# Expert rows of a sparse layer added into three rows of a token by the scatter itself, in place of six rows kept apart

### What is the reference?

```python
scores = jax.nn.sigmoid(x_flat @ w_gate)
_, topk_idx = jax.lax.top_k(scores, TOPK)                  # TOPK = 6
w = jnp.take_along_axis(scores, topk_idx, axis=-1)
w = w / w.sum(-1, keepdims=True) * ROUTE_SCALE
...                                                        # pos: place of a token in its expert, CAP = 128
x_disp = jnp.zeros((E, CAP, C), x.dtype).at[flat_e, pos].set(x_flat[token_ids], mode='drop')
up = jnp.einsum('ecd,edh->ech', x_disp, w_up)
g_r, v_r = jnp.split(up, 2, axis=-1)
h_r = jax.nn.silu(g_r) * v_r
out_r = jnp.einsum('ech,ehd->ecd', h_r, w_down)
y_ts = jnp.where(valid[:, None], out_r[flat_e, pos_c], 0.0)
routed = (y_ts.reshape(N, TOPK, C) * w[:, :, None]).sum(axis=1)
return (shared + routed).reshape(B, T, C)                  # then _layernorm(x + this)
```

### Which lines change?

`routed` gets three rows for each token, and 384 spare rows ahead of them. Expert n scatters with an add into row n mod 3 of the token. A token meets an expert once at most, so rows of one scatter are distinct; two scatters into the same third are kept apart by a wait for the earlier one of that third to land (semaphores `s_row`). Empty slots, whose rows are zero, go to a spare row of their partition. The waits on the row buffers `gy` are restated through the new semaphores. The zeros written into `routed` at the start and the fetch at the end become smaller; the fetched blocks go to other places, so that only the last waits for the dense experts. TensorE adds all three rows, both tiles of a block in one matmul of 512 columns; GpSimd's `e_half` and VectorE's second add are gone.

```diff
-NOWHERE = 1 << 20
+SUMS = 3
...
-        parts = wex[:, 0:ET, :].rearrange("p (n t a) w -> p n t (a w)", n=4, t=LT)
-        in_gx = gx.rearrange("p x e r -> p (x e r)")[:, 0:LT * TOPK * D].rearrange("p (t w) -> p t w", t=LT)
-        in_gy = gy.rearrange("p y e d -> p (y e d)").rearrange("p (t w) -> p t w", t=LT)
-        in_xT = x3T[:, :, 0:TOPK * D]
-        back = [in_gx, in_gy, in_xT, parts[:, 0], parts[:, 1], parts[:, 2], parts[:, 3]]
+        in_gx, in_gy = ([buffer[:, n * LT * SUMS * D:(n + 1) * LT * SUMS * D].rearrange("p (t w) -> p t w", t=LT)
+                         for n in range(2)] for buffer in (gx.rearrange("p x e r -> p (x e r)"),
+                                                           gy.rearrange("p y e d -> p (y e d)")))
+        back = [in_gx[0], in_gx[1], in_gy[0], in_gy[1], x3T[:, :, 0:SUMS * D], x3T[:, :, SUMS * D:2 * SUMS * D],
+                wex[:, 0:LT, :]]
...
-        routed = nc.dram_tensor("routed", (TOK * TOPK, D), F32, kind="Internal").ap()
+        routed = nc.dram_tensor("routed", ((P + TOK) * SUMS, D), F32, kind="Internal").ap()
...
-        s_gy = [sem(f"s_gy{n}") for n in range(YBUF)]
+        s_row = [sem(f"s_row{n}") for n in range(SUMS)]
...
+        def scattered(eng, groups):
+
+            for n in range(SUMS):
+                eng.wait_ge(s_row[n], 16 * len(range(n, groups * EPT, SUMS)))
...
-                         zero[:, 0:D].unsqueeze(1).broadcast_to([P, TOK * TOPK // P, D])).then_inc(s_zero, 16)
+                         zero[:, 0:D].unsqueeze(1).broadcast_to([P, (P + TOK) * SUMS // P, D])).then_inc(s_zero, 16)
...
-            for n in range(YBUF):
-                sp.wait_ge(s_gy[n], 16 * EPT * len(range(n, GROUPS, YBUF)))
+            scattered(sp, GROUPS)
             sp.wait_ge(S["g_tr"], 2 * GROUPS)
             sp.wait_ge(S["g_mt"], 4 * GROUPS)
             at(sp, "h_up", ROUNDS - 1, 1, 1)
             for b in range(DENSE):
-                if b >= 3:
-                    sp.wait_ge(S["q_dn"], 4 * (b - 2))
-                rows = routed[b * L * TOPK:(b + 1) * L * TOPK, :].rearrange("(t p k) d -> p t (k d)", p=P, k=TOPK)
+                if b == DENSE - 1:
+                    sp.wait_ge(S["q_dn"], LT)
+                rows = routed[(P + b * L) * SUMS:(P + (b + 1) * L) * SUMS, :].rearrange("(t p k) d -> p t (k d)", p=P, k=SUMS)
                 sp.dma_start(back[b], rows).then_inc(s_back[b], 16)
...
                 if j >= YBUF:
-                    act.wait_ge(s_gy[j % YBUF], 16 * EPT * (j // YBUF))
+                    scattered(act, j - YBUF + 1)
...
-                for t in range(LT):
-                    n = b * LT + t
-                    if n >= 4:
-                        pe.wait_ge(S["e_sum"], n - 3)
-                    sums = bank[n % 4][:, 0:D]
-                    if b == DENSE - 1:
-                        mm(sums, hshared[:, n * P:(n + 1) * P], wex[0:HS, ET, 2 * D:3 * D], start=True, stop=False)
-                    if t == 0:
-                        pe.wait_ge(s_back[b], 16)
-                    for k in range(TOPK // 2):
-                        last = mm(sums, ident, back[b][:, t, k * D:(k + 1) * D],
-                                  start=k == 0 and b < DENSE - 1, stop=k == TOPK // 2 - 1)
-                    last.then_inc(S["e_pe"], 1)
+                if b >= 4:
+                    pe.wait_ge(S["e_acc"], b - 2)
+                if b == DENSE - 1:
+                    for t in range(LT):
+                        n = b * LT + t
+                        mm(halves(bank[b % 4])[:, t, :], hshared[:, n * P:(n + 1) * P], wex[0:HS, ET, 2 * D:3 * D],
+                           start=t == 0, stop=False, skip_group_check=True)
+                pe.wait_ge(s_back[b], 16)
+                for k in range(SUMS):
+                    last = mm(bank[b % 4][:, :], ident, back[b][:, :, k * D:(k + 1) * D],
+                              start=k == 0 and b < DENSE - 1, stop=k == SUMS - 1, skip_group_check=True)
+                last.then_inc(S["e_pe"], 1)
...
-                V.tensor_scalar(where[:, j, :], gate_dest[:, j, :, 1], float(NOWHERE), None, ALU.add)\
+                V.scalar_tensor_tensor(out=where[:, j, :], in0=gate_dest[:, j, :, 1], scalar=spare_row[:, 0:1],
+                                       in1=which_sum[:, j * EPT:(j + 1) * EPT], op0=ALU.max, op1=ALU.add)\
                     .then_inc(S["g_mt"], 1)
...
-                    for t in range(LT):
-                        n = b * LT + t
-                        dve.wait_ge(S["e_pe"], n + 1)
-                        V.tensor_tensor(lnE_in[:, s % 2, t, :], bank[n % 4][:, 0:D], xtok[:, n, :], ALU.add)\
-                            .then_inc(S["e_sum"], 1)
-                    dve.wait_ge(S["e_sum"], (b + 1) * LT)
-                    at(dve, "e_half", b, 1, 1)
-                    V.tensor_tensor(total, total, half[:, b % 2, :, :], ALU.add).then_inc(S["e_acc"], 1)
+                    dve.wait_ge(S["e_pe"], b + 1)
+                    V.tensor_tensor(total, halves(bank[b % 4]), xtok[:, tiles(b), :], ALU.add).then_inc(S["e_acc"], 1)
...
-            Gp.memset(dests_step[:, :, :], float(L * TOPK))
+            Gp.memset(dests_step[:, :, :], float(L * SUMS))
             Gp.iota(slot_int[:, :], pattern=[[-CAP, E]], base=NSLOT, channel_multiplier=0)
             Gp.iota(own_int[:, :], pattern=[[-CAP, E]], base=NSLOT, channel_multiplier=-1)
-            Gp.iota(dest_int[:, :], pattern=[[P * TOPK, LT], [1, TOPK]], base=-L * TOPK - NOWHERE,
-                    channel_multiplier=TOPK).then_inc(i_ids, 1)
+            Gp.iota(spare_int[:, :], pattern=[[0, 1]], base=0, channel_multiplier=SUMS)
+            Gp.iota(sum_int[:, :], pattern=[[0, E // SUMS + 1], [1, SUMS]], base=0, channel_multiplier=0)
+            Gp.iota(dest_int[:, :], pattern=[[P * SUMS, LT], [0, TOPK]], base=(P - L) * SUMS,
+                    channel_multiplier=SUMS).then_inc(i_ids, 1)
...
                 for i in range(EPT):
+                    n = j * EPT + i
+                    if n >= SUMS:
+                        pool.wait_ge(s_row[n % SUMS], 16 * (n // SUMS))
                     Gp.indirect_dma_start(
                         out=routed, out_offset=bass.IndirectOffsetOnAxis(ap=where[:, j, i:i + 1], axis=0),
-                        in_=gy[:, j % YBUF, i, :], in_offset=None, bounds_check=TOK * TOPK - 1, oob_is_err=False)\
-                        .then_inc(s_gy[j % YBUF], 16)
+                        in_=gy[:, j % YBUF, i, :], in_offset=None, compute_op=ALU.add).then_inc(s_row[n % SUMS], 16)
...
-            def e_half(b):
-
-                pool.wait_ge(s_back[b], 16)
-                if b >= 2:
-                    pool.wait_ge(S["e_acc"], b)
-                k = TOPK // 2
-                rows = [back[b][:, :, n * D:(n + 1) * D] for n in range(k, TOPK)]
-                Gp.tensor_tensor(out=half[:, b % 2, :, :], in0=rows[0], in1=rows[1], op=ALU.add)\
-                    .then_inc(S["e_p"], 1)
-                at(pool, "e_p", b, 1, 1)
-                Gp.tensor_tensor(out=half[:, b % 2, :, :], in0=half[:, b % 2, :, :], in1=rows[2], op=ALU.add)\
-                    .then_inc(S["e_half"], 1)
...
-            e_power(0)
-            for b in range(DENSE):
-                e_half(b)
-                if b:
-                    e_power(b)
-            e_power(NB - 1)
+            for s in range(NB):
+                e_power(s)
```

More of the change, by code:

```diff
@@ L109, in mixed_kernel @@
         own = keep_sb("own", [P, E])
+        spare_row = keep_sb("spare_row", [P, 1])
+        which_sum = keep_sb("which_sum", [P, (E // SUMS + 1) * SUMS])
         rms_both = keep_sb("rms", [P, 2, LT])
@@ L159, in mixed_kernel @@
             x3s[:, 1, 0:LT * TOPK].bitcast(I32)
+        spare_int, sum_int = x3s[:, 1, E:E + 1].bitcast(I32), x3s[:, 1, 2 * E:2 * E + (E // SUMS + 1) * SUMS].bitcast(I32)
         wqv_sb = sb("wqv_sb", [P, DT, QV])
@@ L232, in mixed_kernel @@
         wide = d_sb("wide", [P, 2, LT, P])
-        half = d_sb("half", [P, 2, LT, D])
         lnE, lnE_in = d_sb("lnE", [P, 2, LT, D]), d_sb("lnE_in", [P, 2, LT, D])
@@ L270, in mixed_kernel @@
                    k_mm k_add c_gates q_wide q_up q_gt q_th q_g q_v q_h q_dn
-                   e_pe e_half e_p e_sum e_acc e_st e_var e_pow e_rstd e_ln""".split()
+                   e_pe e_acc e_st e_var e_pow e_rstd e_ln""".split()
         S = {n: sem(n) for n in names}
@@ L1519, in g_rows @@
                 if j >= YBUF:
-                    dve.wait_ge(s_gy[j % YBUF], 16 * EPT * (j // YBUF))
+                    scattered(dve, j - YBUF + 1)
                 for i in (2, 3):
@@ L1635, in _ @@
             Gp.tensor_copy(own[:, :], own_int[:, :])
+            Gp.tensor_copy(spare_row[:, :], spare_int[:, :])
+            Gp.tensor_copy(which_sum[:, :], sum_int[:, :])
             Gp.tensor_copy(dests[:, :, :].rearrange("p t k -> p (t k)"), dest_int[:, :]).then_inc(i_ids, 1)
```

### Where does the old version spend its time?

How to read it: one execution, slowest core, us unless ns; L and a number is a source line. 1 busy time by engine, 2 the same in 40 slices (tenths; PEclk the granted TensorE clock), 3 DMA queues, 4 the chain that set the end, 5 groups by cost and what they waited for, 6 DMA issues and landing times.

```text
span 648.8 us, 11062 instructions
## 1 busy us (share of the span) xinstructions
PE 547.0 (84%) x3658; PEld 405.9 (63%) x3658; DVE 436.8 (67%) x1380; ACT 250.7 (39%) x498; POOL 297.6 (46%) x360
## 2 busy tenths in 40 slices
PE   4646987999989998999989999968769799999773
PEld 2335766757856865865866775754524578887551
DVE  3867554847786886886797787654664765554495
ACT  2503403533543542552651553334234555553000
POOL 1152003203402762671672482483664466777393
PEclk9857988999999999999999999989879999999797
DMA  8999970000000020030020011010572665622892
GB/s 328 390 289 315 387 267 0 2 1 2 1 2 0 22 85 1 0 105 0 0 84 19 0 58 36 1 46 25 202 271 78 216 184 196 198 95 104 332 418 68
DMA packets 45143, 78.30 MB, mean 121 GB/s; under 512 B 3941, under 2 KB 35467, under 8 KB 44592
## 3 DMA queue, kind: packets, MB, share of 16 engines
q1 hardware_dynamic: 34848, 55.56, 25.3%
q0 software_dynamic: 7104, 16.98, 7.5%
q10 hardware_dynamic: 3152, 5.26, 2.3%
HBM read 37.09 MB, written 43.98 MB: 125 GB/s over the span
## 4 chain that ended last, share of the span: by engine, by line
PE 52%; DVE 20%; ACT 8%; issue 7%; POOL 7%; DMA 4%; DVEq 0%; POOLq 0%; ACTq 0%
PE ps L790 8%; PE ps L718 6%; PE ps L801 5%; ACT store_c L537 5%; PE ps L847 4%; PE ps L1017 3%; PE ps L859 3%; PE ps L991 3%; PE ps L975 2%; PE ps L741 2%; PE ps L763 2%; PE ps L817 2%; POOL xtok L1648 2%; PE ps L1041 2%; DMA out<-mix_lnE 1%
## 5 line engine op out<-in xcount | busy, mean ns | idle before, releaser
L1722 POOL DMA_INDIRECT xdisp<-send,slots x84 | 86.7, 1032 | 27.1 <-issue 27.1
L537 ACT ACTIVATE store_c<-ps 128x1024 f32<-128x1024 f32 x64 | 62.0, 1022 | 66.4 <-PE ps L847 66.4
L1733 POOL DMA_INDIRECT routed<-mix_gy,mix_where x64 | 62.8, 980 | 29.3 <-issue 24.2
L801 PE MATMUL ps<-w_sb,hT 128*128 128x256 f32 x256 | 62.2, 393 | 2.2 <-DVE hT L1256 2.2
L790 PE MATMUL ps<-x1hi,w13hi 128*128 128x256 f32 x256 | 60.9, 320 | 2.8 <-DVE hT L1256 2.6
L718 PE MATMUL ps<-xT,win 128*128 128x256 f32 (+1 forms) x192 | 51.9, 418 | 9.3 <-ACT uc L474 3.4
L801 PEld LDWEIGHTS ps<-w_sb,hT 128*128 128x128 f32 x256 | 48.0, 194 | 16.0 <-issue 7.2
L1655 POOL TENSOR_TENSOR rstdA<-mvA,ln_eps 128x2 f32<-128x2 f32 x8 | 1.5, 194 | 114.3 <-DVE mvA L1164 114.3
L790 PE MATMUL ps<-x1lo,w13hi 128*128 128x256 f32 x256 | 51.9, 284 | 0.0
L790 PE MATMUL ps<-x1hi,w13lo 128*128 128x256 f32 x256 | 51.8, 284 | 0.0
L718 PEld LDWEIGHTS ps<-xT,win 128*128 128x128 f32 x192 | 38.0, 206 | 20.5 <-ACT uc L474 6.2
(11 more groups left out here) (259 smaller groups left out, 1218.2 us busy)
## 6 DMA issues: line engine op xcount, KB each, us to landing
routed<-send SPq DMA_DIRECT2D x1, 12288.0 KB, 80.3
xdisp<-send SPq DMA_DIRECT2D x1, 8832.0 KB, 48.0
mix_gx<-xdisp SPq DMA_DIRECT2D x16, 552.0 KB, 4.1
mix_wex<-in_wexp SPq DMA_DIRECT2D x1, 6144.0 KB, 20.6
mix_wex<-routed SPq DMA_DIRECT2D x4, 1536.0 KB, 21.7
xtok<-in_x SPq DMA_DIRECT2D x1, 2048.0 KB, 18.4
w13raw<-in_w SPq DMA_DIRECT2D x2, 1024.0 KB, 21.1
out<-mix_lnE ACTq DMA_DIRECT2D x8, 256.0 KB, 3.1
```

The lines of the kernel that those rows point to most:

```text
L537: nc.scalar.activation(prob[n % 2][:, 2 * p:2 * p + 2, :], ps[:, 3 + 2 * p:5 + 2 * p, :], ACT.Exp)\
L801: last = mm(halves(bank[1])[:, t, :], hT[:, h, t * P:(t + 1) * P], w2_sb[:, h, :], start=h == 0, stop=h == HT - 1)
L1722: Gp.indirect_dma_start(out=xdisp, out_offset=bass.IndirectOffsetOnAxis(ap=to[:, t, k:k + 1], axis=0), in_=row[:, t, :], in_offset=None, b ...
L1733: Gp.indirect_dma_start(out=routed, out_offset=bass.IndirectOffsetOnAxis(ap=where[:, j, i:i + 1], axis=0), in_=gy[:, j % YBUF, i, :], in_o ...
```

### How fast was the old version?

| | us |
|---|---|
| time, median of 3 runs (lowest to highest) | 651.51 (650.83 to 652.04) |
| the profiled execution: its own time / its span | 651.19 / 648.8 |
| TensorE busy | 547.0 (84%) |
| VectorE busy | 436.8 (67%) |
| GpSimd busy | 297.6 (46%) |
| mean TensorE clock granted, as a share of full speed | 0.952 |

### What was expected?

The prediction took the experts' stage (TensorE and GpSimd at nearly one pace) and the tail as bounds. A tail gain of 15 us against 6 us back for the scatters gave 642 us, range 632 to 682.

### Faster or slower?

Run time went up by 3.0%.

| | before | after |
|---|---|---|
| time, median (lowest to highest), us | 651.77 (650.83 to 656.62) | 670.87 (669.44 to 677.16) |
| the profiled execution: its own time / its span, us | 651.19 / 648.8 | 670.41 / 668.6 |
| GpSimd busy, us | 297.6 | 316.3 |
| first scatter starts, us | 511.48 | 512.30 |
| last scatter starts, us | 599.62 | 631.95 |

The change makes the kernel slower: the ratio of the times after to before is 1.0302 (95% interval 1.0255 to 1.0349), 19.1 us. The two spans differ by 19.8 us. From the table, 0.8 of it lies ahead of the first scatter, 31.5 between the first and the last start (119.65 against 88.14), 1.3 in the last landing, and the tail gives 13.9 back.

A forecast was written before the change was run, and what follows sets the result against it.

The forecast's parts named there:

- The step that failed: Experts' stage: scatters start at TensorE's pace, or a third of the landing if longer; 63 steps take 92 us, not 88.
- The landing: Experts' stage: an adding scatter lands 3.9 us after issue, 4.4 beside fetches of expert rows; up to about 4.1 hides behind TensorE.
- the very wait that was feared: Experts' stage: each scatter waits for the third before it to land; beyond about 4.1 us, a third of the landing sets the pace.
- The chance of being slower: Experts' stage: landings of 6.5 us set 2.17 us a scatter, 137 us for 63, about 688 us in all; chance of slower 0.32.
- The tail: From the last landing to the end: half the bytes fetched, GpSimd's halves and VectorE's second add gone; 32 us, a gain of 15.
- TensorE's sums of seven blocks: In the tail: 5.5 us for the first two blocks, 2.5 for each of five more, 1.2 for the shared rows.
- What follows the last sum: End of the tail: 8.6 us, counted from 639.5 us in the kernel before, less one add.
- Fewer zeros written at the start: Start of the kernel: fewer zeros written early are off the path; no gain counted.

### Why was the prediction wrong?

The main cause of the outcome is that an add makes GpSimd's issuing of a scatter longer: 1.54 us in place of 0.97 for 128 rows of 1 KB, so that with the usual gap of 0.30 us scatters start 1.85 us apart at the closest in place of 1.28. The experts' stage has 64 of them. Before, TensorE set the pace there, with a turn of 5.49 us for every four scatters (1.37 us each), and GpSimd was close behind; after, GpSimd alone sets it. On average the starts lie 1.90 us apart in place of 1.40. Put on the kernel before and nothing else changed, the add took the time from 651.15 to 679.24 us; taken off the changed kernel, and nothing else changed, from 670.87 to 641.12.

Point by point:

- The step that failed: the forecast let the landing alone grow under the add, and left the issuing at 0.97 us. It priced a scatter as the larger of TensorE's turn over four scatters (1.37 us) and a third of the landing, 92 us from the first start to the last. Measured: 119.65 us from the first start to the last (88.14 before). Of these, 63 steps of 1.85 us are 116.6 us; the other 3.1 us are what waits and a copy of rows left there.
- The landing was sized well where nothing else ran and too low beside the fetches of expert rows, and it hardly mattered. The estimates were 3.9 us alone and 4.4 beside the fetches. The last adding scatter landed in 3.75 us (2.42 before); with the add alone put on the kernel before, the median was 5.3 us beside the fetches (520 to 560 us) and 3.8 after 580 us. By the forecast's own pricing such landings would have made about 95 us (an estimate: 22 steps at a third of 5.3 us, 41 at 1.37). In the change each scatter waits for the landing of the third before it. Three starts 1.85 us apart take 5.55 us, so these chains of three seldom held GpSimd up: 4.4 us of idle time in all, in 8 places, and 0.30 us of each stands before any scatter. The longer issuing hid the very wait that was feared.
- The chance of being slower was put down to landings of 6.5 us, which would let the chains of three set the pace (about 688 us in all). The side was right and the mechanism was not: with the add put on the kernel before, whose scatters wait for no landing of another, the stage still took 121.1 us from the first start to the last landing, against 90.6.
- The tail, from the last landing to the end, was right in sum: forecast 32 us and a gain of 15; measured 32.9 us, from 46.8, a gain of 13.9. Inside it sizes were off both ways. TensorE's sums of seven blocks took 22.0 us (640.14 to 662.18) in place of 19.2. Most of that is a misreading: 5.5 us were taken for the first two blocks, but in the kernel before they are the first block alone, and the two took 7.7. The 2.5 us for each later block came out (2.6) by luck: it was worked out as six matmuls of 417 ns, where the trace of the kernel before has twelve to a block, which overlap and take 2.83 us. What follows the last sum took 6.4 us in place of 8.6. That the change brings these 2.2 us is not shown: this profile ends 2.6 us after VectorE's last instruction, that of the kernel before 4.8, and that of the changed kernel without the add, whose tail has the same work, 4.7; there the tail took 34.6 us, a gain of 12.2.
- Fewer zeros written at the start were said to be off the path. The first scatter started at 512.30 us after and at 511.48 before, so no gain shows there.

So the tail's gain is there, and the scatters pay 33 us for it. That 670.87 us lies inside the forecast's range of 632 to 682 us is luck: the only way to a slower time that the forecast named was slow landings, and they did not make it. Without the add the rest of the change makes the kernel faster by 1.5% (ratio 0.9849, interval 0.9767 to 0.9931), but then a token's rows overwrite one another in place of being summed.

TensorE's sums, by two stretches of the kernel after (us, busy time and instructions of each engine, granted clock, share of the DMA engines, GB/s):

```profile
640.00:648.00 8.00, 7.86 (x13) 3.46 (x14) 1.69 (x6) 0.00 (x0) 0.52 (x2) 0.68 1.02 411
648.00:658.00 10.00, 10.00 (x25) 4.24 (x23) 8.99 (x32) 0.00 (x0) 3.70 (x8) 1.00 0.54 206
```

In the first stretch the granted clock is 0.68 of full speed on average, after 14.4 us in which TensorE had no work (at 636 to 640 us it stood at 0.50, the lower of its two levels of 1.2 and 2.4 GHz); the first two blocks' 7.7 us (640.14 to 647.87) fall there, as the first block's 5.50 us of the kernel before fell in a stretch at 0.51. In the second stretch it is 1.00 and TensorE is busy throughout, so the fetches are no longer what the sums wait for.

What stays open is why the add makes the issuing longer. The records show more packets for the same bytes: 6,144 more over 64 scatters. The kernel before has 148 indirect scatters and 7,104 packets, 48 each; with the add a scatter of 128 rows has 144. Their sizes, with the add (the changed kernel, 612 to 632 us) and without it (the changed kernel with the add taken off, 588 to 600 us), in stretches with hardly any other transfer:

```profile
DMA packets 1572, 1.43 MB, mean 72 GB/s; under 512 B 176, under 2 KB 1572, under 8 KB 1572
```

```profile
DMA packets 434, 1.20 MB, mean 100 GB/s; under 512 B 144, under 2 KB 144, under 8 KB 432
```

That fits 144 packets as one for each row of 1 KB and 16 small ones, and 48 as 32 of four rows and 16 small ones. A page of the Trainium skill, DMA: Bandwidth & Descriptors, in its section SWDGE vs HWDGE vs iDMA, says that GpSimd computes the descriptors on this path in software and that a packet is preferably up to 4,096 bytes. The plain scatters of this trace agree with that size, and the adding ones stay at one row. That GpSimd's longer time goes into building more of them was not tried.

### What carries over to other kernels?

Before an indirect scatter is made to add, compare the time that GpSimd needs to issue one with what paces the stage: here 0.57 us more on each of 64 scatters cost about 30 us (679.24 us in place of 651.15 with the add alone, 641.12 in place of 670.87 with the add alone taken off), though the bytes are the same and the landings hardly mattered. Look at how close the issuing engine is to the critical engine (1.28 us a scatter beside 1.37 of TensorE here), since there is then hardly any slack to hide a longer instruction in. A gain in a tail, however well counted, is to be set against the stage that feeds it, instruction by instruction.

### What did the runs show of the hardware?

An adding scatter also keeps the DMA engines longer. In stretches in which hardly anything but scatters moved data, the software queue of the changed kernel took 61.9% of the 16 engines' time (612 to 632 us), and that of the changed kernel without the add 24.7% (588 to 600 us):

```profile
q0 software_dynamic: 1572, 1.43, 61.9%
```

```profile
q0 software_dynamic: 432, 1.18, 24.7%
```

For 1.43 MB that is 12.4 us of all engines against 3.0 us for 1.18 MB, about 3.4 times as much a byte. A shorter issue might have had little room, by an estimate: 128 KB with the add come to about 1.1 us of all 16 engines, beside the 1.28 us at which plain scatters follow one another. No run tried it.

The issuing is not small: 0.97 us of 2.42 plain, and 1.54 us of 3.75 with the add, are spent on GpSimd, and they repeat for each scatter, while the rest overlaps with the next. The Trainium skill's page DMA: Bandwidth & Descriptors, in its section Anatomy of one DMA, calls the generation of descriptors a small and variable part of a fixed cost of some 2 us. If GpSimd's time on a scatter is that generation, which no run here separates, the trace differs for these scatters.
